# Sixteen output tiles, two per PSUM bank, summed while Y's rows are fetched; the layer norms' epsilon and last step on GpSimd

## What was changed

In the second layer sixteen output tiles take part while Y's groups arrive, two to a PSUM bank (eight banks); a multiplication with a row of zeros opens each bank, and the sums are then added without a start flag. The remaining six tiles follow in the eight banks' first halves. VectorE takes the two halves of a sum by two scaled additions in place of a reduction and one. In both layer norms GpSimd adds epsilon, raises to -1/2 and also subtracts the mean and multiplies; four slots hold mean, variance and the result.

```diff
+        FIRST = 16
+
+        def moments(it):
+            at = 12 + 3 * (it % 4)
+            return ln[0:rows_of(it), at:at + 1], ln[0:rows_of(it), at + 1:at + 2], ln[0:rows_of(it), at + 2:at + 3]
+
+        def pair_of(it):
+            return (it | 1) + 1 if it < FIRST else it + 1
...
             for it in range(T):
                 m, s = rows_of(it), it % 2
-                gp.wait_ge(s_tail, TAIL * it + 5)
-                G.tensor_tensor(ln[0:m, s, 9:10], ln[0:m, s, 8:9], mhalf[0:m, :], ALU.pow).then_inc(s_rstd, 1)
+                mean, var, rstd = moments(it)
+                gp.wait_ge(s_tail, TAIL * it + 4)
+                G.tensor_scalar(rstd, var, LN_EPS, None, ALU.add).then_inc(s_rstd, 1)
+                gp.wait_ge(s_rstd, 2 * it + 1)
+                G.tensor_tensor(rstd, rstd, mhalf[0:m, :], ALU.pow).then_inc(s_rstd, 1)
+                gp.wait_ge(s_ao, 12)
+                if it == T - 1:
+                    G.memset(AO3[:, it, :], 0.0).then_inc(s_x1, 1)
+                    gp.wait_ge(s_x1, T)
+                gp.wait_ge(s_rstd, 2 * it + 2)
+                G.tensor_scalar(AO3[0:m, it, :], hc[0:m, s, :], mean, rstd, ALU.subtract, ALU.mult).then_inc(s_x1, 1)
...
             for it in range(T):
-                m, s = rows_of(it), it % 2
-                gp.wait_ge(s_tail1, 5 * it + 5)
-                G.tensor_tensor(ln[0:m, s, 9:10], ln[0:m, s, 8:9], mhalf[0:m, :], ALU.pow).then_inc(s_rstd1, 1)
+                m = rows_of(it)
+                h = hb[0:m, it % HB, :]
+                mean, var, rstd = moments(it)
+                gp.wait_ge(s_tail1, TAIL * it + 4)
+                G.tensor_scalar(rstd, var, LN_EPS, None, ALU.add).then_inc(s_rstd1, 1)
+                gp.wait_ge(s_rstd1, 2 * it + 1)
+                G.tensor_tensor(rstd, rstd, mhalf[0:m, :], ALU.pow).then_inc(s_rstd1, 1)
+                gp.wait_ge(s_rstd1, 2 * it + 2)
+                G.tensor_scalar(h, h, mean, rstd, ALU.subtract, ALU.mult).then_inc(s_fin, 1)
...
-            def norm_in(h, m, s, sem_, base_):
-                V.bn_stats(ln[0:m, s, 0:6], h).then_inc(sem_, 1)
+            def norm_in(h, it, sem_, base_):
+                m, s = rows_of(it), 6 * (it % 2)
+                at = 12 + 3 * (it % 4)
+                V.bn_stats(ln[0:m, s:s + 6], h).then_inc(sem_, 1)
                 dv.wait_ge(sem_, base_ + 1)
-                V.bn_aggr(ln[0:m, s, 6:8], ln[0:m, s, 0:6]).then_inc(sem_, 1)
-                dv.wait_ge(sem_, base_ + 2)
-                V.tensor_scalar(ln[0:m, s, 8:9], ln[0:m, s, 7:8], LN_EPS, None, ALU.add).then_inc(sem_, 1)
-
-            def x1_rows(it):
-                m, s = rows_of(it), it % 2
-                if it == T - 1:
-                    V.memset(AO3[:, it, :], 0.0).then_inc(s_x1, 1)
-                    dv.wait_ge(s_x1, T)
-                dv.wait_ge(s_rstd, it + 1)
-                V.tensor_scalar(AO3[0:m, it, :], hc[0:m, s, :], ln[0:m, s, 6:7], ln[0:m, s, 9:10],
-                                ALU.subtract, ALU.mult).then_inc(s_x1, 1)
+                V.bn_aggr(ln[0:m, at:at + 2], ln[0:m, s:s + 6]).then_inc(sem_, 1)
...
-            def out_rows(it):
-                m, s = rows_of(it), it % 2
+            for it in range(T):
+                m = rows_of(it)
                 h = hb[0:m, it % HB, :]
-                dv.wait_ge(s_rstd1, it + 1)
-                V.tensor_scalar(h, h, ln[0:m, s, 6:7], ln[0:m, s, 9:10], ALU.subtract, ALU.mult).then_inc(s_fin, 1)
-
-            for it in range(T):
-                m, s = rows_of(it), it % 2
-                h = hb[0:m, it % HB, :]
-                dv.wait_ge(s_H, it + 1)
+                ps = PSALL[0:m, it // 2, it % 2 * 256:it % 2 * 256 + 256] if it < FIRST else PSALL[0:m, it - FIRST, 0:256]
+                dv.wait_ge(s_H, pair_of(it))
                 if it >= HB:
                     dv.wait_ge(s_out[it % HB], 16 * (it // HB))
                 dv.wait_ge(s_x1back, 16)
-                V.tensor_reduce(h, PSALL[0:m, it % 6, 0:2 * D].rearrange("p (c d) -> p d c", c=2), AX.X,
-                                ALU.add).then_inc(s_tail1, 1)
-                dv.wait_ge(s_tail1, 5 * it + 1)
-                V.scalar_tensor_tensor(h, h, down_y[0:m, :], AO3[0:m, it, :], ALU.mult, ALU.add).then_inc(s_tail1, 1)
-                dv.wait_ge(s_tail1, 5 * it + 2)
-                norm_in(h, m, s, s_tail1, 5 * it + 2)
-                if it:
-                    out_rows(it - 1)
-            out_rows(T - 1)
+                V.scalar_tensor_tensor(h, ps[:, 0:D], down_y[0:m, :], AO3[0:m, it, :], ALU.mult, ALU.add).then_inc(s_tail1, 1)
+                dv.wait_ge(s_tail1, TAIL * it + 1)
+                V.scalar_tensor_tensor(h, ps[:, D:2 * D], down_y[0:m, :], h, ALU.mult, ALU.add).then_inc(s_tail1, 1)
+                dv.wait_ge(s_tail1, TAIL * it + 2)
+                if it >= 4:
+                    dv.wait_ge(s_fin, it - 3)
+                norm_in(h, it, s_tail1, TAIL * it + 2)
...
+            for b in range(FIRST // 2):
+                TE.matmul(PSALL[:, b, :], U[0:1, :], AT[0:1, 0, 0:512], start=True, stop=False)
             for k, (t0, nt) in enumerate(SL):
                 pe.wait_ge(s_xp, 12 + 2 * (k + 1))
-                for it in range(6):
+                for it in range(FIRST):
                     for jt in range(t0, t0 + nt):
-                        m = TE.matmul(PSALL[:, it, 0:2 * D], AT[:, jt, it * P:(it + 1) * P],
+                        m = TE.matmul(PSALL[:, it // 2, it % 2 * 256:it % 2 * 256 + 256], AT[:, jt, it * P:(it + 1) * P],
                                       xpY[:, jt, :, :].rearrange("p c d -> p (c d)"),
-                                      start=(jt == 0), stop=(jt == T - 1))
-                    if k == len(SL) - 1:
-                        m.then_inc(s_H, 1)
-            for it in range(6, T):
-                pe.wait_ge(s_tail1, 5 * (it - 6) + 1)
-                spread(it, it % 6, xpY, s_H, 12, 2)
+                                      start=False, stop=(jt == T - 1 and it % 2 == 1))
+                    if k == len(SL) - 1 and it % 2:
+                        m.then_inc(s_H, 2)
+            for it in range(FIRST, T):
+                pe.wait_ge(s_tail1, TAIL * (2 * (it - FIRST) + 1) + 2)
+                spread(it, it - FIRST, xpY, s_H, 12, 2)
```

More of the change, by code:

```diff
@@ L102, in adj_resnorm2_kernel @@
         flag = sb("flag", [1, 1], I32)
-        ln = sb("ln", [P, 2, 12])
+        ln = sb("ln", [P, 24])
         ring = sb("ring", [P, 6, RW])
@@ L252, in adj_resnorm2_kernel @@
         W_IN = 16 * len(SMALL)
-        TAIL = 5
+        TAIL = 4
         behind = {}
@@ L932, in _ @@
                     attention_rows(2 * it + 1)
-                if it == T - 1:
-                    x1_rows(it - 1)
                 h = hc[0:m, s, :]
@@ L946, in _ @@
                 dv.wait_ge(s_tail, TAIL * it + 2)
-                norm_in(h, m, s, s_tail, TAIL * it + 2)
-                if 0 < it < T - 1:
-                    x1_rows(it - 1)
+                norm_in(h, it, s_tail, TAIL * it + 2)
                 if it >= 5:
                     rank_steps([(0, it - 5), (1, it - 5)])
-            x1_rows(T - 1)
             rank_steps([(0, 17), (1, 17)])
```

## What the kernel has to compute

```python
def _layernorm(x, axis=-1, eps=1e-5):
    m = jnp.mean(x, axis=axis, keepdims=True)
    v = jnp.var(x, axis=axis, keepdims=True)
    return (x - m) / jnp.sqrt(v + eps)

def _L0_gnn_ref(t, x, adj, alpha, beta):
    deg = jnp.clip(adj.sum(axis=1), 1.0)
    dis = deg ** (-0.5)
    adj_norm = dis[:, None] * adj * dis[None, :]
    diffusion = adj_norm @ x - x
    norms = jnp.maximum(jnp.linalg.norm(x, axis=-1), COS_EPS)
    sim = x @ x.T / (norms[:, None] * norms[None, :])
    attn = jax.nn.softmax(beta * sim * adj, axis=1)
    return diffusion + jax.nn.sigmoid(alpha) * (attn @ x - x)

def _L1_gnn_ref(X, A, W, a):
    XW = jnp.matmul(X, W)
    f = W.shape[1]
    s_col = jnp.matmul(XW, a[0, :f])
    s_row = jnp.matmul(XW, a[0, f:])
    Z1 = jax.nn.leaky_relu(s_row[:, None] + s_col[None, :], negative_slope=0.01)
    den = jnp.exp(Z1)
    num = jnp.matmul(A, den)
    att = jnp.where(num != 0, den / jnp.where(num != 0, num, 1.0), 0.0)
    H = jnp.matmul(A, jnp.matmul(att, XW))
    return H

x = _layernorm(x + _L0_gnn_ref(L0_gnn_t, x, adj, L0_gnn_alpha, L0_gnn_beta), axis=-1)
x = _layernorm(x + _L1_gnn_ref(x, adj, L1_gnn_W, L1_gnn_a), axis=-1)
```

## The kernel as it stood

| | us |
|---|---|
| median of 3 runs | 858.36 |
| lowest run | 855.36 |
| profiled execution, its own time | 855.78 |
| its span in the profile | 854.0 |
| TensorE busy | 710.3 (83%) |
| VectorE busy | 649.8 (76%) |
| ScalarE busy | 449.4 (53%) |
| GpSimd busy | 282.1 (33%) |

### One profiled run, no edit

One profiled execution on the slowest core, in us unless ns is written; L12 is line 12 of the kernel. 1 busy time (PEld: TensorE's weight loads), 2 busy tenths in 40 slices (PEclk: granted clock), 3 DMA queues, 4 the chain that ended last, 5 costly groups with the idle time before them and its releaser, 6 DMA issues.

```text
span 854.0 us, 13449 instructions
## 1 busy us (share of the span) xinstructions
PE 710.3 (83%) x4380; PEld 385.9 (45%) x4380; DVE 649.8 (76%) x1428; ACT 449.4 (53%) x705; POOL 282.1 (33%) x294
## 2 busy tenths in 40 slices
PE   5599999999978988635699759999999999954895
PEld 5243333333367877523245324444444444423684
DVE  3599999999977899979284737786787777861484
ACT  2488888888830356773002536665666666730000
POOL 5378888777821211107300630000000000017231
PEclk9999999999958999755799979999999999987798
DMA  9944436940000000028900110000000000024010
GB/s 206 211 79 82 82 66 173 411 199 1 1 5 1 20 20 14 14 75 300 410 6 1 37 31 1 2 1 0 1 2 1 0 2 1 1 74 121 18 38 21
DMA packets 24552, 58.22 MB, mean 68 GB/s; under 512 B 2634, under 2 KB 13918, under 8 KB 24478
## 3 DMA queue, kind: packets, MB, share of 16 engines
q0 software_dynamic: 7744, 33.39, 15.4%
q1 hardware_dynamic: 16734, 23.92, 7.9%
HBM read 51.59 MB, written 20.96 MB: 85 GB/s over the span
## 4 chain that ended last, share of the span: by engine, by line
PE 53%; DVE 28%; issue 11%; ACT 2%; POOL 2%; DMA 2%; another core or an unknown queue 1%; DVEq 0%; POOLq 0%; SPq 0%; ACTq 0%
PE PSALL L1492 13%; PE PSALL L1478 12%; PE PSALL L1298 7%; DVE ring L724 6%; DVE R L733 6%; PE PSALL L1411 6%; PE PSALL L1471 3%; PE PSALL L1226 2%; PE PSALL L1278 2%; DVE R L845 2%; PE PSALL L1516 2%; POOL X L427 1%; DVE XN L845 1%; PE PSALL L1354 1%
## 5 line engine op out<-in xcount | busy, mean ns | idle before, releaser
L369 POOL TENSOR_TENSOR R<-R,ring 128x452 f32<-128x452 f32 (+1 forms) x126 | 151.7, 1205 | 33.1 <-ACT ring L462 31.6
L733 DVE SCALAR_TENSOR_TENSOR R<-ring,R 128x452 bf16<-128x452 f32 (+1 forms) x132 | 134.7, 1021 | 0.0
L1478 PE MATMUL PSALL<-AT,R 128*128 x516 | 119.2, 359 | 4.2 <-issue 1.4
L1278 PE MATMUL PSALL<-R,AO 128*128 128x452 bf16 (+2 forms) x396 | 98.8, 359 | 16.8 <-DVE R L733 15.8
L462 ACT ACTIVATE ring<-ring,sm 128x452 f32<-128x452 f32 (+1 forms) x132 | 88.6, 671 | 27.7 <-DVE ring L724 21.1
L1226 PE MATMUL PSALL<-XN 128*128 128x452 f16 (+2 forms) x396 | 98.7, 360 | 4.6 <-issue 4.2
L1298 PE MATMUL PSALL<-R,AT 128*128 128x256 f16 (+1 forms) x836 | 100.5, 282 | 0.0
L470 ACT ACTIVATE R<-ring,sm 128x452 bf16<-128x452 f32 (+1 forms) x132 | 88.7, 672 | 4.3
L1298 PEld LDWEIGHTS PSALL<-R,AT 128*128 128x128 bf16 (+1 forms) x836 | 83.1, 101 | 12.0 <-issue 0.2
L1492 PE MATMUL PSALL<-ring,X 128*128 128x452 f32 (+1 forms) x188 | 85.5, 571 | 0.0
L423 POOL MEMSET R<- 128x108 f32 x1 | 0.2, 188 | 252.3 <-PE PSALL L1492 252.3
(11 more groups left out here) (247 smaller groups left out, 1095.7 us busy)
## 6 DMA issues: line engine op xcount, KB each, us to landing
AT<-in_adjT POOLq DMA_DIRECT2D x22, 677.0 KB
ATd<-AT SPq DMA_DIRECT2D x2, 7447.0 KB, 31.0
XWd<-ring SPq DMA_DIRECT2D x11, 128.0 KB, 1.8
x1d<-AO SPq DMA_DIRECT2D x1, 1408.0 KB, 5.8
out<-ring SPq DMA_DIRECT2D x21, 64.0 KB, 1.5
Yd<-R SPq DMA_DIRECT2D x1, 768.0 KB, 3.7
Yd<-R SPq DMA_DIRECT2D x1, 640.0 KB, 4.1
AT<-ATd,idx POOLq DMA_INDIRECT x22
```

What stands on the lines that cost most here:

```text
L369: i = G.tensor_tensor(ES_, ES_, z, ALU.add)
L733: V.scalar_tensor_tensor(F[0:rows, RW:RW + w], z, 1.0, F[0:rows, 0:w], ALU.subtract, ALU.subtract).then_inc(s_low, 1)
L1278: m = TE.matmul(PSALL[:, c, 0:w], half_[0:rows, jt, :], F[0:rows, o:o + w], start=(jt == 0 and k == 0), stop=(jt == T - 1 and k == 2))
L1478: TE.matmul(PSALL[:, b, 0:w], d, AT[:, bass.ds(k, 1), c0:c0 + w].rearrange("p o j -> p (o j)"), start=False, stop=False)
```

## Measured

Run time went up by 1.6%.

The changed kernel takes 868.77 us against 855.38 us, a ratio of 1.0157 with a 95% interval of 1.0136 to 1.0178: 1.6% slower. The profiled executions have spans of 868.2 and 854.0 us.

The account below looks back on a forecast made before the run. VectorE bounds the first norm; in the last stage the late first tile, then TensorE, ends last. From 858.4 us, 8 lost there and 9 to 10 gained in the first norm gave 857, leaned to 854, range 838 to 868.

Parts of the forecast that it names:

- the late first tile: Last stage: the first tile comes out at about 823 us, 20 us later than before.
- GpSimd's price: Last stage: power and two more instructions on GpSimd, estimated at 1.4 us a tile; 22 tiles end near 855 us.
- the first norm's gain: First layer norm: two instructions, 0.49 us by 22 tiles, are 10.8 us off VectorE, of which 9 to 10 count.
- the time of the indirect fetch wasn't filled: Last stage, while Y is fetched: TensorE lacks no work, its starving stays, and 65 multiplications are done by 795.7 us.
- TensorE's end at 844: Last stage: TensorE ends at 844 us, as before the change.
- the slower rate of the kernel before: Last stage, after Y's fetch: TensorE does 67 multiplications in 10.0 us, then 164 at 0.108 us each.
- The power had its row: Last stage: GpSimd's power takes 0.577 us a tile, read from the profile rows of the kernel before.
- the prediction's own rival: Last stage: GpSimd takes 2.1 us a tile, tiles end at 870, kernel 873 us; chance of any slower time 0.06.
- Little else ends last there: First layer norm: VectorE is busy almost throughout, so 9 to 10 of the 10.8 us taken off it count.
- the lean to the fast side: Last stage: a shorter starving would start the tiles earlier, so 854 us was given in place of the sum, 857.
- The sum was 857: Whole kernel: the last stage's loss and the first norm's gain, added to 858.4 us, give 857.
- 8 were forecast: Last stage: the last step ends near 855 us against 846.9, 8 us lost.

## Afterwards

### Why the prediction was wrong: the late first tile was seen, GpSimd's price and the first norm's gain were not

**The main cause.** The kernel is slower because of the new order of the sums in the last stage. With sixteen tiles under way at once, none is finished before 296 multiplications; the first sum is read at 820.4 us in place of 803.6. The 22 norms used to run beside TensorE's work and ended 2.5 us after its last multiplication (844.3 us); now half of them run after it, as TensorE ends at 841.0 us and the last norm at 860.7. With the old order put back and all else as changed the kernel took 850.72 us against 853.79 of the kernel before, a ratio of 0.9963 (0.9942 to 0.9984). With only the second norm's instructions put back on VectorE it still took 863.96 us, 1.0117 (1.0094 to 1.0140); its last stage was 11.8 us longer than that of the kernel before, that of the changed kernel 16.0 us.

**Right: the time of the indirect fetch wasn't filled.** The prediction read from seven multiplications in six microseconds, with "issue" as the wait, that TensorE did not lack work there, and put the first tile at about 823 and TensorE's end at 844. They came at 820.4 and 841.0, three us early: the crawling was over 1.7 us sooner, and in the ten us from 796 the granted clock was 0.97 and TensorE did 91 multiplications, where it had been 0.75 and 71. (1.00 is 2.4 GHz and 0.50 is 1.2; from 790 to 796, while TensorE crawled, the clock was 0.50 in the changed kernel and 0.56 in the one before.) The prediction had taken the slower rate of the kernel before for granted. With Y fetched by plain DMAs, its rows left in another order, all 352 multiplications ran in one piece and the first tile came 34.6 us after the first multiplication, not 47.0. So the indirect fetch is what goes with the standing still, though that run made the fetch shorter and issued it from SyncE as well; that the engine waits for its instructions is what "issue" suggests, and no run here showed it directly. The Trainium skill, page "Runtime: NRT & Kernel Launch", section "Instruction fetch mechanics", says that an engine's instructions are refilled in blocks by a DMA queue of its own and that the cost is mostly hidden. The trace agrees that there are such refills, and in the run with plain DMAs also that one can be hidden: one packet of the instruction queue q8 lies between 780 and 784 us in the kernel before, where TensorE crawled for some 10 us, and one between 784 and 788 us in the run with plain DMAs, where no multiplication waited. Whether TensorE crawled because a refill came late, no run here shows.

**The step that failed first: GpSimd's time for a tile.** The prediction took 1.4 us, as an estimate, for epsilon, power and the last step. The trace has 0.221 + 0.569 + 0.803 us and three short gaps, 1.76 us. Over 22 tiles the difference is 22 x 0.36 = 7.9 us; as the first tile came 2.6 us earlier than forecast, the last step ended at 860.7 in place of 855. The power had its row and was priced right (0.577 us). For the other two instructions and the gaps the estimate left 0.82 us, and they took 1.19, the last step alone 0.803: that is the term that was mis-sized. No row of the kernel before had a price for it, so the range had to be open to 2 us a tile, as the prediction's own rival (2.1 us a tile, 873 us) was.

**The second: the first norm's gain.** The prediction took 0.49 us off VectorE for each of 22 tiles and counted 9 to 10 us. When the fetch of AT began, which hangs on the ranking, 6.1 us had come through. TensorE held back a part: from 275 to 290 us it was busy all 15 us in both kernels, and from 262 to 290 VectorE was idle 9.8 us where it had been idle 6.3. When Y's fetch began 1.8 us were left. The rest was lost mostly in the indirect fetch of XW, where ScalarE stood for 15.3 us in place of 8.7; 3.4 us of the gain went there, so not all of the longer wait counted. With XW fetched by a plain DMA in both kernels, its rows left in another order, ScalarE did not stand, and the changed kernel was 6.4 us ahead at Y's write. The 1.8 is also one draw: in four profiled kernels with the same instructions up to Y's write the lead there was 1.8 to 7.3 us, and with the old order of sums put back, where the last stage costs about what it did before, the kernel was 3.1 us faster than the kernel before by the medians of ten and thirteen runs. "Little else ends last there" overlooked TensorE in the first tiles and said nothing of the 370 us from AT's fetch to Y's write.

**The third: the lean to the fast side.** The sum was 857 against 858.4, and 854 was given because the standing still might be shorter. Nothing in the rows said so, and it wasn't: TensorE crawled from about 782 to 794 us, with 13 multiplications, where it had crawled from about 785 to 796 in the kernel before.

**The sum again, with the measured terms.** From the first fetch of Y to the end of the span 89.4 us became 105.3, a loss of 16.0 where 8 were forecast, and the 7.9 us by which GpSimd's pace was underpriced are the size of that difference; ahead of it 1.8 us were won where 9 to 10 were forecast. 16.0 - 1.8 = 14.2 us is the difference of the two spans. The order of the sums makes 11.8 of the 16.0 us and GpSimd's slower norm 4.2; with the old order its 1.76 us a tile cost nothing, as TensorE needs 2.4 us. The forecast also started 3 us high, from 858.4, the median of three runs; the ten runs beside the changed kernel's have 855.38.

### What to carry to other kernels

Idle time of an engine is only room for more work if it is idle for lack of work; where the wait is "issue", as it was here, more work given to it there is left over for later. Interleaving more outputs at once puts off the first finished one, and what consumes them must then have the pace to catch up: compare its time for all outputs with the time that is left. A gain made early is only a gain once it has passed every later stretch with a wait of its own, so read it again at each mark on the way.

### What the runs showed of the hardware that was not expected

GpSimd's power on 128x1 numbers took 0.569 us with VectorE at work on the sums of the last stage, and up to 2.583 us in the first norm beside VectorE's comparisons. It grew with them: 1.25 us beside two comparisons of 640 columns (0.54 us each), 2.58 us at the end of the loop, and in each of the last 14 tiles it ended 0.03 to 0.05 us after a comparison. One of these tiles in the timeline of the changed kernel, where the power ends with the second of two comparisons, 319.64 + 1.92 = 321.56 and 320.64 + 0.87 = 321.51:

```profile
319.64 1.92 POOL L405 TENSOR_TENSOR ln<-ln,sm 128x1 f32<-128x1 f32 x1
...
319.58 0.88 DVE L862 TENSOR_SCALAR R<-R,st 128x1280 bf16<-128x1280 f32 x1
...
320.64 0.87 DVE L862 TENSOR_SCALAR R<-R,st 128x1280 bf16<-128x1280 f32 x1
```

The Trainium skill, page "SBUF — State Buffer", section "SBUF: two separate sides", says that VectorE, in its two-port modes or with two inputs from SBUF, and GpSimd share a pair of ports, that whoever starts first holds it for a whole instruction, and that the other is blocked. The trace agrees with that, if the comparison is in such a mode, which no run here shows: the first comparison starts 0.06 us before the power, and the power ends 0.05 us after the second.

ScalarE's standing still in the indirect fetch of XW was, in the profiled executions, 8.7 us in the kernel before, 15.3 in the changed one, 9.3 with the old order of sums, 12.4 with the second norm on VectorE and 13.0 with Y fetched by plain DMAs, although the instructions of that stretch are the same in the last four. With the old order of sums and with the second norm on VectorE, TensorE (5.9 and 10.7 us) and VectorE (8.5 and 11.6 us) stood there too, with "issue" as what they waited for. A difference of some 6 us between two profiled executions can thus come from a stretch that neither edit touches.

GpSimd's last step takes 0.80 us on 20 rows as on 128, each of 128 numbers; how the price goes with the length of a row, no run here shows.
